# Four chained layers on eight cores: row biases as one-row matmuls, side products in column tiles, early clears, new engine orders

## The edit

- Five row biases (L1bp, L2bq, L2bv, L2out_b, L3b_self) are no longer added by VectorE or GpSimd: a matmul of a row of ones (K=1) with the bias row, 512 columns, opens the accumulation in the bank. The row vector is loaded to one partition.
- The bias of V in layer 1 is added after the attention, on the transposed output, with the factor 1/16.
- The side products have cond (padded to 32 columns) as stationary operand, in column tiles of 32, and 256 columns of weights; two copies and four transposes bring the result back to channels on partitions.
- The comparisons of the selection take two samples at a time. V is computed with head parity on the partition halves, and ScalarE copies it in two pieces.
- By-sample scaling has one half on ScalarE and one on VectorE; the transposes before it go to two banks.
- GpSimd clears everything first; several sums move from GpSimd to VectorE. All four order strings are new; the adjacency is a stream of its own.

```diff
 ORDER = {
-    "act": "ppaaaaaa0aa011000011010010101111000100101111001101010001101000111010010111",
-    "pool": "ppqaaa0011aa000011101011010101001100101011",
-    "pe": "pqppqaaaqqppaaqpqpqaaaa0aa0100101101000101010010101011111000010110010111101010101001000111010100010111010010111",
-    "dve": "ppqppqaqpaqpq0101aaaa0000100111110000010111101001101000011001101110110101010100110000101110100111",
+    "act": "ppaaaa00aaa10010010a1110100011011100000100111101100110110000001110101101001111",
+    "pool": "ia01a00011101a0110a00010101110a011100011",
+    "pe": "qppqqpapqapqpqpaaqa0aa0aa100011101000110101001010011a11100001001001110111001010010101a0011010110001011101001111",
+    "dve": "pqpqpaqpqppqa00101j1j00000111101aa0000110j111010011001000aj1001011011010a1110101001010100011111010011",
 }
...
+            def clear():
+                yield
+                pool.memset(ones_b[:], 1.0).then_inc(s["ones_set"], 1)
+                pool.memset(neg_half[:], -0.5).then_inc(s["ones_set"], 1)
+                for g in G:
+                    pool.memset(vbd[g][:], 0.0).then_inc(s["vbd_zeroed", g], 1)
+                    pool.memset(vbd3[g][:], 0.0).then_inc(s["slots_cleared"], 1)
+                    pool.memset(z3[g][:], 0.0).then_inc(s["zeros"], 1)
...
-                pool.wait_ge(s["ld_cond"], 32)
-                pool.tensor_tensor(outb_row[:], cond_row[:], bc(ROW("L2out_b"), 1, NT), ALU.mult).then_inc(s["p_outb"], 1)
-                yield
-                for g in G:
-                    pool.memset(vbd3[g][:], 0.0).then_inc(s["zeros"], 1)
-                    pool.memset(z3[g][:], 0.0).then_inc(s["zeros"], 1)
-                pool.wait_ge(s["zeros"], 12)
-                for g in G:
-                    for b in range(GB):
-                        for d in range(2):
-                            i = pool.tensor_copy(vbd3[g][:, b, d, :, :, D], bc(mask_q, 1, HQ))
-                i.then_inc(s["zeros"], 1)
...
-                pool.wait_ge(*done("l1_x", g))
-                pool.wait_ge(s["ld_row"], 16)
-                pool.tensor_tensor(x1b[g][:], x1[g][:], bc(ROW("L1bp"), 1, TG), ALU.add).then_inc(s["l1_xb", g], 1)
...
+            def bias_row(dst, name):
+
+                pe.wait_ge(s["ld_const"], 16)
+                pe.wait_ge(s["ld_row"], 16)
+                pe.matmul(dst[:, 0:TG * C].rearrange("p (t c) -> p t c", t=TG), ones[0:1, :], bc(ROW(name), 1, TG), start=True, stop=False)
...
+                for names, src, at in ((("L1g", "L1b", "L3sq"), cond_pad, 0), (("L2scale", "L2shift"), fsil, C)):
+                    for k in range(KC):
+                        for j, name in enumerate(names):
+                            i = pe.matmul(A_[PAD * j:PAD * j + PAD, at:at + C], src[:, k, :], W(name, k),
+                                          start=(k == 0), stop=(k == KC - 1), tile_position=(0, PAD * j))
...
-                project_row(D_, "L1v", ht[g]).then_inc(s["l1_v", g], 1)
+                for b in range(GB):
+                    for k in range(KC):
+                        for j in range(2):
+                            i = pe.matmul(D_[64 * j:64 * j + 64, b * P:(b + 1) * P], ht[g][:, k, b * S:(b + 1) * S], W("L1v", k, j * P, j * P + P),
+                                          start=(k == 0), stop=(k == KC - 1))
+                i.then_inc(s["l1_v", g], 1)
...
+                bias_row(B_, "L2bq")
                 project_row(B_, "L2q", xn[g]).then_inc(s["l2_q", g], 1)
                 yield
+                bias_row(C_, "L2bv")
                 project_row(C_, "L2v", xn[g]).then_inc(s["l2_v", g], 1)
...
+            def by_sample(dst, src, gain, bias, g, linked):
+
+                dve.wait_ge(s["p_linked"], linked)
+                for b in range(GB):
+                    n = GB * g + b
+                    i = dve.tensor_scalar(dst[:, 1, b * S:(b + 1) * S], src[:, b * S:(b + 1) * S], gain[:, 1, n:n + 1], bias[:, 1, n:n + 1],
+                                          ALU.mult, ALU.add)
+                return i
...
-                for b in range(GB):
-                    for j in range(2):
-                        lo = 64 * (b % 2)
-                        src, add = (ap.rearrange("p (q h d) -> p q h d", h=2, d=D)[:, :, j, :]
-                                    for ap in (rows(D_)[lo:lo + 64, b // 2], ROW("L1bv")[lo:lo + 64]))
-                        i = dve.tensor_tensor(vbd[g][64 * j:64 * j + 64, b, :, j, 0:D], src, add, ALU.add)
-                i.then_inc(s["l1_vbd", g], 1)
```

More of the change, by code:

```diff
@@ L104, in build @@
         neg_half = sb("neg_half", [P, TG])
-        small = sb("small", [P, len(VECTORS) * KC + KC * B + HR + HQ + 2])
+        small = sb("small", [P, len(VECTORS) * KC + KC * PAD + HR + HQ + 2])
         vec = small[:, 0:len(VECTORS) * KC].rearrange("p (v k) -> p v k", k=KC)
         rest = small[:, len(VECTORS) * KC:]
[L108 to L114, removed]
+        cond_pad = rest[:, 0:KC * PAD].rearrange("p (k b) -> p k b", k=KC)
+        cond_t = cond_pad[:, :, 0:B]
+        mask_r = rest[:, KC * PAD:KC * PAD + HR]
+        mask_q = rest[:, KC * PAD + HR:KC * PAD + HR + HQ]
+        mean_of = rest[:, KC * PAD + HR + HQ:]
+        rowvec = sb("rowvec", [1, len(ROWVECS) * C])
+        spread = sb("spread", [P, len(SPREAD) * C + L + 1])
+        w_label = spread[:, len(SPREAD) * C:len(SPREAD) * C + L]
+        b_label = spread[:, len(SPREAD) * C + L:]
         cond_row = sb("cond_row", [P, NT, C])
@@ L128, in ROW, with SPREAD_ROW @@
             return rowvec[:, i * C:(i + 1) * C]
+        def SPREAD_ROW(name):
+            i = SPREAD.index(name)
+            return spread[:, i * C:(i + 1) * C]
         bk = [KC, B]
         lnr, rng, cmax, lkey, sel, mask_t = (sb(n, [P, *bk]) for n in ("lnr", "rng", "cmax", "lkey", "sel", "mask_t"))
-        esil, fsil, side = (sb(n, [P, *bk]) for n in ("esil", "fsil", "side"))
+        esil, fsil = (sb(n, [P, KC, PAD]) for n in ("esil", "fsil"))
+        side = sb("side", [P, *bk])
         stat = sb("stat", [P, GROUPS, KC, 2, GB])
@@ L154, in build @@
         x1 = per_group("x1", row)
-        x1b = per_group("x1b", row)
+        v2 = per_group("v2", row)
         z = per_group("z", row)
@@ L277, in side_work @@
-            def side_work():
+            def clear():
+                yield
+                pool.memset(ones_b[:], 1.0).then_inc(s["ones_set"], 1)
[4 more added lines that the diff above has]
+                    pool.memset(z3[g][:], 0.0).then_inc(s["zeros"], 1)
+                pool.wait_ge(s["ld_small"], 16)
+                for g in G:
+                    pool.wait_ge(s["vbd_zeroed", g], 1)
+                    pool.tensor_scalar(vbd[g][:, :, :, :, D].rearrange("p b q j -> p (b q) j"), bc(mean_of, 1, GB * H // 2), float(S), None,
+                                       ALU.mult).then_inc(s["vbd_ready", g], 1)
+                pool.wait_ge(s["slots_cleared"], 2)
+                for g in G:
+                    slots = vbd3[g][:].rearrange("p b d q h e -> p (b d q) h e")
+                    pool.tensor_copy(slots[:, :, :, D], bc(mask_q, 1, GB * 2 * HQ)).then_inc(s["slots_filled"], 1)
@@ L278, in side_work, with link @@
+            def side_work():
+                own = [0]
+                def link(i):
+                    own[0] += 1
+                    i.then_inc(s["pool_side_own"], 1)
+                    pool.wait_ge(s["pool_side_own"], own[0])
                 yield
                 pool.wait_ge(s["p_gains"], 1)
-                pool.wait_ge(s["ld_const"], 32)
+                pool.wait_ge(s["ld_small"], 16)
                 def linked(gain, bias, norm_g, norm_b):
-                    link(pool.tensor_tensor(side[:], gain[:], bc(V(norm_b), 2, B), ALU.mult))
-                    pool.tensor_tensor(gain[:], gain[:], bc(V(norm_g), 2, B), ALU.mult).then_inc(s["p_linked"], 1)
-                    pool.tensor_tensor(bias[:], bias[:], side[:], ALU.add).then_inc(s["p_linked"], 1)
+                    link(pool.tensor_tensor(side[:], gain, bc(V(norm_b), 2, B), ALU.mult))
+                    pool.tensor_tensor(gain, gain, bc(V(norm_g), 2, B), ALU.mult).then_inc(s["p_linked"], 1)
+                    pool.tensor_tensor(bias, bias, side[:], ALU.add).then_inc(s["p_linked"], 1)
@@ L311, in side_work @@
-                i.then_inc(s["zeros"], 1)
[L313 to L317, removed]
-            def group(g):
+                pool.wait_ge(s["ld_spread"], 16)
+                pool.tensor_tensor(bout[:], SPREAD_ROW("L3bout0"), SPREAD_ROW("L3bout1"), ALU.add).then_inc(s["p_bout"], 1)
@@ new lines, in group, with norm_scale @@
+            def group(g):
+                own = [0]
+                def norm_scale(name):
+                    pool.wait_ge(*done(name + "_mv", g))
+                    own[0] += 1
+                    pool.tensor_scalar(rstd[g][:], mv[g][:, :, 1], EPS, None, ALU.add).then_inc(s["pool_norm_own", g], 1)
+                    pool.wait_ge(s["ones_set"], 2)
+                    pool.wait_ge(s["pool_norm_own", g], own[0])
```

(154 more changed lines are left out.)

181 lines of the change are left out of this document (82 added, 99 removed).

## The program it belongs to

```python
# layer 0: mean per channel, rank within the sample, mask
score = mean(x, tokens); key = cond ** (1 / score)
sel = key >= sort(key)[C - 128]; alpha = sum(score) / sum(score[sel])
x = x * (sel & (cond < 0.9)) * alpha
# layer 1: norm with gain and bias by sample, 16 heads of 16, no scaling
gamma, beta = cond @ Wg.T + bg, cond @ Wb.T + bb
h = gamma * (norm(x) * ln_g + ln_b) + beta
q, k, v = h @ Wqkv.T + bqkv
h1 = (softmax(q k^T) / 16) v @ Wp.T + bp + x
x = gamma * (norm(h1) * ln_g + ln_b) + beta + h1
# layer 2: linear attention, modulated by silu(cond)
q, k, v = norm(x) @ Wq + bq, ... ; q = softmax(q, head); k = softmax(k, tokens)
y = q (k^T v); scale, shift = split(silu(cond) @ emb_W + emb_b)
x = x + cond * (silu(norm(y) * (1 + scale) + shift) @ out_W + out_b)
# layer 3: graph attention in two directions, 20 keys, mask and label bias from adj (int32, 11 labels)
sf = concat(x, where(sum(x) == 0, 0, cond)) @ W_self.T + b_self
x = x + relu(sf + attention(adj) + attention(adj^T))
```

## Baseline

| what | before |
|---|---|
| median of 3 runs | 168.35 us (167.83 to 168.73) |
| profiled execution: span of the slowest core | 165.7 us (cores 159.3 to 165.7) |
| busy: TensorE (PE), its weight loads | 128.5 us (78%), 106.4 us |
| busy: VectorE (DVE), ScalarE (ACT), GpSimd (POOL) | 106.4 (64%), 60.0, 54.2 us |
| chain that ended last | PE 43%, DVE 32%, ACT 7%, issue 6%, POOL 5%, DMA 3% |
| 30 to 40 us | DVE 9.72 busy, POOL 9.94, PE 4.74 of 10 |
| 50 to 60 us | DVE 9.69 busy, PE 6.80 of 10 |

### Profiler output for the unedited kernel

How to read it: one execution, slowest core, us unless ns; L and a number is a source line. 1 busy time by engine, 2 the same in 40 slices (tenths; PEclk the granted TensorE clock), 3 DMA queues, 4 the chain that set the end, 5 groups by cost and what they waited for, 6 DMA issues and landing times.

```text
span 165.7 us, 3204 instructions; the slowest of 8 cores (159.3 to 165.7 us)
## 1 busy us (share of the span) xinstructions
PE 128.5 (78%) x1280; PEld 106.4 (64%) x1280; DVE 106.4 (64%) x236; ACT 60.0 (36%) x141; POOL 54.2 (33%) x89
## 2 busy tenths in 40 slices
PE   1699999744979859996849989672878999888750
PEld 1699999733847548674528878551656898666440
DVE  0186428899999994367495967955381604449973
ACT  4200032842322336151121366508621154766530
POOL 6000055999400000003444815202059500225550
PEclk9999999998799975559755999958799999999996
DMA  4999999300000000000000000000000000000011
GB/s 136 241 319 318 278 224 410 127 0 4 2 0 0 0 4 0 0 0 4 2 0 0 0 0 0 6 0 0 0 0 0 4 4 0 4 4 0 32 54 45
DMA packets 4014, 9.20 MB, mean 56 GB/s; under 512 B 416, under 2 KB 3360, under 8 KB 3360
## 3 DMA queue, kind: packets, MB, share of 16 engines
q1 hardware_dynamic: 3440, 8.64, 17.6%
q10 hardware_dynamic: 560, 0.36, 0.8%
HBM read 8.47 MB, written 0.52 MB: 54 GB/s over the span
## 4 chain that ended last, share of the span: by engine, by line
PE 43%; DVE 32%; ACT 7%; issue 6%; POOL 5%; DMA 3%; ACTq 0%; DVEq 0%; POOLq 0%
PE bank L516 14%; PE bank L523 8%; DVE z L893 6%; DMA x<-in_x 3%; PE bank L644 3%; DVE kbd L912 3%; DVE vbd L926 3%; PE bank L530 3%; PE bank L656 2%; PE bank L746 2%; DVE stats L883 2%; POOL rstd L317 2%; PE bank L561 2%; ACT q1t L415 2%; DVE z L1064 1%
## 5 line engine op out<-in xcount | busy, mean ns | idle before, releaser
L316 POOL TENSOR_SCALAR rstd<-mv 128x2 f32<-128x2 f32 x8 | 1.8, 226 | 52.1 <-DVE mv L887 52.1
L516 PE MATMUL bank<-ht,w 128*128 128x256 f32 x48 | 15.1, 470 | 2.7 <-ACT ht L444 1.8
L893 DVE TENSOR_SCALAR z<-x,mv,rstd 128x256 f32<-128x256 f32 x12 | 14.5, 1253 | 2.9 <-POOL rstd L317 2.9
L523 PE MATMUL bank<-w,ht 128*128 128x256 f32 x64 | 15.3, 387 | 0.0
L516 PEld LDWEIGHTS bank<-ht,w 128*128 128x128 f32 x48 | 10.9, 238 | 5.7 <-ACT ht L444 2.4
L523 PEld LDWEIGHTS bank<-w,ht 128*128 128x128 f32 x64 | 12.5, 198 | 1.9
L516 PE MATMUL bank<-orow,w 128*128 128x80 f32 (+1 forms) x64 | 11.4, 331 | 0.7 <-ACT orow L482 0.7
L530 PE MATMUL bank<-ident,z 128*128 128x128 f32 x24 | 5.1, 349 | 8.5 <-DVE z L893 8.5
L364 POOL TENSOR_TENSOR z<-z,max 128x320 f32<-128x320 f32 x8 | 5.8, 727 | 17.4 <-DVE max L1068 17.4
L516 PEld LDWEIGHTS bank<-orow,w 128*128 128x128 f32 x64 | 9.5, 191 | 1.8 <-ACT orow L482 0.9
L530 PEld LDWEIGHTS bank<-ident,z 128*128 128x128 f32 x24 | 3.3, 169 | 10.5 <-DVE z L893 10.0
(11 more groups left out here) (156 smaller groups left out, 307.3 us busy)
## 6 DMA issues: line engine op xcount, KB each, us to landing
w<-in_w SPq DMA_DIRECT2D x2, 1024.0 KB, 14.9
w<-in_w SPq DMA_DIRECT2D x1, 1792.0 KB, 24.9
first_w<-in_first_w SPq DMA_DIRECT2D x1, 1280.0 KB, 8.7
rowvec<-in_rowvec SPq DMA_DIRECT2D x1, 1030.0 KB, 14.8
adj<-in_adj SPq DMA_DIRECT2D x1, 880.0 KB, 20.9
cond_row<-in_cond SPq DMA_DIRECT2D x2, 256.0 KB, 19.0
out<-q1t SPq DMA_DIRECT2D x4, 128.0 KB, 1.7
x<-in_x SPq DMA_DIRECT2D x1, 256.0 KB, 2.8
```

The source lines that it names most:

```text
L516: i = pe.matmul(dst[:, mh * n:(mh + 1) * n], W(name, k, mh * P, mh * P + P), rhs(k), start=(k == 0), stop=(k == KC - 1))
L523: i = pe.matmul(dst[:, t * C:(t + 1) * C], src[:, k, t * P:(t + 1) * P], W(name, k), start=(k == 0), stop=(k == KC - 1))
L893: i = dve.tensor_scalar(z[g][:, t], src(t), mv[g][:, t, 0:1], rstd[g][:, t:t + 1], ALU.subtract, ALU.mult)
```

## Expected

No engine was taken to bound the whole span; VectorE bounds the early stage, about 25 to 60 us. 168.35 - 19 gross gain + 5 added TensorE work + 2 waits = 156 us, 8 in 10 between 150 and 163.

## Timing with the edit

The edit cost 9.5% of the run time.

The kernel after took 184.2 us (median of 4, 183.95 to 186.42) against 168.54 us before. The ratio of the times is 1.0945, 95% interval 1.0881 to 1.1008. All ratios here are taken over the executions that compare: those in which one die ran over 1% longer than the other at a lower clock, or that took over 1.5% longer than the fastest of the same kernel, are left out, while the medians are over all executions.

The account below looks back on a forecast made before the run.

Parts of the forecast that it names:

- The side products: Opening chain: ten products of 256 columns, some 4 us, plus copies and transposes replace 40 small ones; 3 us back.
- The clears on GpSimd: Early stage: clearing at program start, while first loads are awaited, gives some 7.5 us back, nearly all on the chain.
- the whole stall: Early stage, VectorE: group 1's normalisation stands at 9.18 us instead of 0.8, ending when GpSimd's clears end.
- The V copies: Early stage: these copies leave VectorE, 2.40 us per group, about 3 us on the chain.
- the split by-sample steps: Scaling by sample, 8 pieces of 0.415 us in a row, is halved in two places on the chain; 2.5 us.
- the spread adjacency: Early stage, VectorE: three adjacency passes of 1.97 us remain but are spread out; 2 us back.
- the gross 19 us: Whole kernel: the expected saving before 5 us of added TensorE work and 2 us of waits are set against it.
- V in sixteen pieces: TensorE: computing V in sixteen pieces instead of four costs perhaps 1.5 us more per group.
- The one-row products: TensorE: ten added products of 512 columns, about 0.77 us each at the full rate.
- the worst case: TensorE takes all 11 us of added products at a halved clock, 22 us, and groups wait on each other: 171 us.
- Waits for TensorE: Whole kernel: TensorE's 128.5 us of busy time do not shrink, so 2 us of the gain are lost waiting for it.
- The strongest way to end slower: TensorE's added products all on the chain at a halved clock, groups waiting on each other: 171 us; slower: 0.05.

## Review

### Why the prediction was wrong

The forecast was 156 us, faster; measured were 184.2 us, slower by 9.45%.

The main cause of the outcome is twofold, and each half was shown by undoing it alone. First, the bias products of one row: streaming the same columns over 128 rows instead brought the time from 1.0945 to 1.0152 times that of the kernel before, some 13 us, and the median clock of the dies from 0.86 to 0.92. Second, the new turns of the two groups from layer 2 on: with the old turns alone the kernel took 171.8 us, ratio 1.0163. With both undone it took 162.95 us, 0.956 times the kernel before.

Point by point:

- The clears on GpSimd, moved to the start, were to free the second group's normalisation on VectorE, about 7.5 us. The mechanism held: 9.18 us became 0.73 us, no clear runs later than 8.3 us, and the step ends 6.2 us earlier. The clears were not the whole stall: a product of 2.39 us that the change drops ran on GpSimd ahead of them, and moving the clears alone was not tried. The Trainium skill, SBUF — State Buffer, "SBUF: two separate sides", says that VectorE, in some of its instructions, and GpSimd share a port pair as an exclusive lock, which the first to start holds for its whole instruction while the other waits. The trace before agrees as far as the stall ended, at 39.5 us, just behind the last clear, at 39.3 us; it lasted over at least five GpSimd instructions in a row.
- The V copies, the split by-sample steps and the spread adjacency were to give the early stage some 6 us more. The lead at the end of layer 1 is 7.2 us for group 0 and 6.1 us for group 1, little more than the stall alone gave back, and some third of the gross 19 us that the forecast counted, most of which lay in this stretch. So the gain was mis-sized too; what each of these steps gave was not separated.
- The side products were to give 3 us back. In the opening stage nothing came back: the first masked x is added at 25.76 instead of 24.98 us. That their TensorE time, 3.64 us, fits the forecast's 4 us is luck, since ten products are 20 instructions, whose durations of 0.63 us overlap. TensorE first waits 1.8 us for a VectorE step, the silu of cond, that only 8 of the 20 read; two copies and four transposes follow, and in the new order the counts of the selection stand behind them.
- V in sixteen pieces instead of four was priced at 1.5 us more per group. It cost next to nothing: 3.9 us for both groups, against two times 1.89 us before.
- The one-row products were priced at 0.77 us each, 5 us of them on the chain. This is the step that failed first. That price comes to two instructions of 256 columns at 387 ns, but each product is two instructions of 512. A pair takes 1.05 us at the full clock and 2.0 us at the lower level, on average 1.5 us, and 8% of the span, 14.6 us, is their share of the chain. Left out altogether they gave back some 10 us.
- TensorE's clock was taken as given for all work but the worst case. It was part of the change: the projections behind the products rose from 387 to 521 ns an instruction. Put ahead of the same projections of the kernel before, with nothing else changed, the one-row products brought it from 169.4 to 187.3 us in the one execution that compares; over 128 rows they brought it from 170.25 to 174.6 us.
- Waits for TensorE were allowed 2 us in all. The new turns from layer 2 on alone cost some 13 us: group 0's context product was put ahead of group 1's projections, TensorE stood still for 2.72 us there, and the groups came apart by 14.1 us at the opening of layer 3, so that the last group ends almost alone. With 128-row products the same turns still leave them 10.2 us apart, with the old turns 2.6 us. Which of the four engines' strings matters most was not separated.
- The strongest way to end slower was named rightly, a halved clock and groups waiting on each other, but priced at 171 us, with the whole gross gain kept, and given a chance of 0.05. The prediction did not ask what the added TensorE work does to the clock of the work behind it.

On the clock, the Trainium skill, TensorE: Matmul & The Clock Gate, "Part 1: The HAM clock gate (the 'warmup' mystery)", says that the throttled state is the default and activity releases it. The trace agrees as far as it goes: after the wait of 2.72 us the engine was at the lower level in both kernels. What the kernel then ran made the difference: with one-row products between the projections it stayed low for 13 us of work without a gap, with 128-row products it was back before the first projection.

That the cause is the number of rows occupied, and not the values that came with the 128 rows (the biases were 128-fold), was not shown: a run with 128 rows of which 127 hold zeros was not made. The load of the bias vector is ruled out by the pair of kernels built on the kernel before, where it was the same in both.

### What to carry to other kernels

A matmul of one row to add a bias is not the cheap half of a fused step: look at the granted clock of the stretch behind it, and try the product over all rows (the kernels here that did so added each bias 128-fold; one that gives the right sum was not run), or leave the addition on an engine that has idle time. When TensorE carries the chain, read an order change by the distance between the streams at a late common step. A wait in a fixed order cost twice here: the 2.72 us, and the lower clock of the work behind it. Price an added product by the nearest row with its own count of instructions, here two for each float32 product, and by what the group held the engine for, not by the mean duration.

### What the runs showed of the hardware that was not expected

- From its start to that of the next product, a pair of 512-column float32 instructions takes 1.05 us with one row (84.67 to 85.72 us) and 0.86 us with 128 rows (95.67 to 96.53 us in the kernel with full rows), both at the full clock: fewer rows were slower, not faster. For ten pairs that is some 2 us (an estimate from these two); the rest of the 13 us went with the higher clock.
- Added work was not dearer than none: the kernel with the products over all rows (1.0152, two executions) was not slower than the same kernel with none (1.032, three executions), and the clock of its cores was higher (0.92 against 0.88).
- With both undone the cores ran at a clock of 0.96, above the 0.91 of the kernel before.
